# Last stage: the residual addition moved ahead of the gated rows, the statistics behind them, and the last dense products started on half of the turned rows

### What does this kernel compute?

```python
x = x + attn(layernorm(x))      # sign weights, 32 heads, 8 key/value heads
x = x + xattn(layernorm(x))     # rational read, rotary attention, state write, then gated MLP (below)
x = x + ffn(layernorm(x))       # dense 1024x1024 product, bias, and per-batch low-rank adapters

def layer_forward(h, ...):                        # the xattn block
    h = rat_write(h, attention(rat_read(h)))      # first write
    g_in, u_in = rat_read(h)                      # second read
    mlp = silu(g_in @ W0.T) * (u_in @ W1.T)       # gate and up products
    return rat_write(h, mlp, ...)                 # second write

def rat_write(res, y, ...):
    o_d, A_B = y @ wod.T, y @ wab.T + b
    delta = softplus(o_d[..., H:] @ du.T + du_b)
    A_neg = -softplus(A_logit); A_bar = exp(delta * A_neg)
    B_bar = (A_bar - 1) / (A_neg - eps) * B_proj
    return hs * [A_bar, 1] + out * [B_bar, delta * B_skip]

def ffn(x, ...):
    return x @ kernel + bias + (x @ A_eff.T) @ B_eff.T + (x @ A_s.T) @ B_s.T
```

### What was edited?

`add_state` is split in two. The addition of `h_out` into `x1` comes ahead of `gated`; the statistics, now `state_stats`, come behind it. The small operation `low_lo(0, i + 2)`, which prepares the low part of the next tile's write, goes from between addition and statistics to behind the two `bn_stats`. Before the first round, `gated(1, 4)` moves ahead of the statistics of tile 0. In the round that has a dense part alone (round 9), TensorE's first four chunks of the dense product wait for one of the two copies of the turned rows, and the other four for both.

```diff
@@ VectorE
-            def add_state(i, low_next=False):
+            def add_state(i):
                 x1_t = x1[:, ds(i, 1), :].rearrange("p o n -> p (o n)")
                 dve.wait_ge(W["hn_ready"][1], 2 * i + 4)
                 dve.tensor_tensor(x1_t, x1_t, h_out, ALU.add).then_inc(f_step, 1)
-                if low_next:
-                    low_lo(0, i + 2)
+
+            def state_stats(i, low_next=False):
                 wait_apart(dve, (f_step, 5 * i + 1))
                 for h in range(2):
                     dve.bn_stats(st[:, 0, h, :], x1[:, ds(i, 1), h * 512:(h + 1) * 512]).then_inc(f_step, 1)
+                if low_next:
+                    low_lo(0, i + 2)
                 wait_apart(dve, (f_step, 5 * i + 3))
                 dve.bn_aggr(mv[:, 0, :], st[:, 0]).then_inc(f_step, 1)
                 dve.wait_ge(f_step, 5 * i + 4)
@@ VectorE, round_
                     write_end(1, i - 1, h_mid[1 - u], h_out)
+                if second:
+                    add_state(i - 1)
                 if first:
                     gated(i)
                 if second:
-                    add_state(i - 1, first and done != LAST)
+                    state_stats(i - 1, first and done != LAST)
@@ VectorE, ahead of the rounds
             write_end(1, 0, h_0, h_out)
             add_state(0)
             gated(1, 4)
+            state_stats(0)
             run_rounds(dve, round_)
@@ TensorE, round_
                 if dense and second:
                     adapters_in(i)
                 elif dense:
-                    pe.wait_ge(fT_ready, 3 * i - 4)
+                    pe.wait_ge(fT_ready, 3 * i - 5)
@@ TensorE, round_
-                if dense:
+                if dense and not second:
+                    dense_hi(0, range(3, 4))
+                    pe.wait_ge(fT_ready, 3 * i - 4)
+                    dense_hi(0, range(4, KC))
+                elif dense:
                     dense_hi(0, range(3, KC))
```

### What did one profiled run look like?

The page is one execution under the profiler, slowest core; times in us unless marked ns, Lnnn a source line. Parts: engine busy times, 40 slices in busy tenths (PEclk is TensorE's granted clock), DMA queues, the critical chain, the costliest instruction groups (busy, mean ns, idle before and its releaser), DMA issues.

```text
span 890.7 us, 15530 instructions
## 1 busy us (share of the span) xinstructions
PE 802.4 (90%) x5770; PEld 419.9 (47%) x5770; DVE 671.7 (75%) x1410; ACT 455.7 (51%) x880; POOL 288.4 (32%) x294
## 2 busy tenths in 40 slices
PE   4899999999999999799996798877789999999987
PEld 3575442333333333356764332225656656656643
DVE  7875668889898886567776768646689888889861
ACT  5475518767777778123342367554435435444421
POOL 1100007767777778211010046442112222121100
PEclk9999999999999999999998578668989999999998
DMA  8677522323232232201225124512001011010011
GB/s 338 223 247 234 161 84 71 94 71 94 71 93 81 84 93 80 82 26 45 64 85 155 37 69 142 161 51 51 1 1 25 25 49 24 24 47 12 28 34 59
DMA packets 76932, 76.01 MB, mean 85 GB/s; under 512 B 37645, under 2 KB 64157, under 8 KB 76606
## 3 DMA queue, kind: packets, MB, share of 16 engines
q1 hardware_dynamic: 75278, 68.90, 24.9%
q10 hardware_dynamic: 1584, 6.19, 2.1%
HBM read 53.75 MB, written 21.04 MB: 84 GB/s over the span
## 4 chain that ended last, share of the span: by engine, by line
PE 58%; DVE 25%; ACT 6%; issue 5%; POOL 2%; DMA 2%; SPq 1%; DVEq 0%; POOLq 0%; ACTq 0%; PEldq 0%
PE psum L1757 8%; PE psum L2133 5%; PE psum L1843 5%; PE psum L1894 5%; DVE m_neg L1353 4%; PE psum L1951 4%; PE psum L2054 4%; PE psum L1958 3%; PE psum L1883 3%; PE psum L1904 3%; PE psum L2151 3%; PE psum L2027 2%; PE psum L2088 2%; PE psum L2142 2%; ACT region_p L1101 1%
## 5 line engine op out<-in xcount | busy, mean ns | idle before, releaser
L1353 DVE TENSOR_REDUCE m_neg<-psum 128x1 f32<-128x512 f32 x256 | 165.5, 682 | 26.6 <-PE psum L1843 24.6
L955 ACT ACTIVATE region_x<-psum 128x512 f32<-128x512 f32 x256 | 142.7, 597 | 55.9 <-PE psum L1883 54.4
L713 POOL TENSOR_TENSOR region_p<-region_x 128x2048 f32<-128x2048 f32 x32 | 145.2, 4537 | 38.4 <-ACT region_x L955 24.9
L1843 PE MATMUL psum<-ops 96*128 96x512 f16 x256 | 96.4, 384 | 5.9 <-DVE m_neg L1353 5.1
L1883 PE MATMUL psum<-ops 98*128 98x512 f16 x256 | 95.6, 381 | 0.9 <-ACT region_x L955 0.8
L1757 PE MATMUL psum<-region_x,region_w 128*128 128x512 f16 x320 | 73.9, 386 | 1.2 <-ACT region_x L865 1.2
L1894 PE MATMUL psum<-region_x,v_g 128*32 128x512 f32 x512 | 67.8, 604 | 0.0
L1843 PEld LDWEIGHTS psum<-ops 96*128 96x128 f16 x256 | 24.8, 97 | 87.7 <-DVE m_neg L1353 70.0
L2133 PE MATMUL psum<-region_a,c_o 128*128 128x512 f16 x256 | 63.0, 393 | 1.2 <-ACT c_o L1059 1.2
L1951 PE MATMUL psum<-sign_o_all,region_a 128*128 128x512 f16 x256 | 60.2, 387 | 4.0 <-DVE region_p L1436 2.8
L1101 ACT ACTIVATE region_p<-psum 128x512 f32<-128x512 f32 (+2 forms) x96 | 39.1, 462 | 37.9 <-PE psum L2043 37.6
(11 more groups left out here) (265 smaller groups left out, 1598.2 us busy)
## 6 DMA issues: line engine op xcount, KB each, us to landing
ops<-q_scr SPq DMA_DIRECT2D x48, 128.0 KB, 2.5
region_a<-in_x SPq DMA_DIRECT2D x8, 512.0 KB, 8.8
region_a<-in_w_q SPq DMA_DIRECT2D x8, 512.0 KB, 7.9
region_w<-in_kern SPq DMA_DIRECT2D x16, 256.0 KB, 3.0
kern_scr<-region_w SPq DMA_DIRECT2D x32, 128.0 KB, 1.9
region_p<-in_x SPq DMA_DIRECT2D x8, 512.0 KB, 3.6
region_a<-kern_scr ACTq DMA_DIRECT2D x8, 512.0 KB
out<-region_w SPq DMA_DIRECT2D x7, 512.0 KB, 2.6
```

What stands on the lines that cost most here:

```text
L713: pool.tensor_tensor(pair_sum[:, n], prob_a[:, 2 * n], prob_a[:, 2 * n + 1], ALU.add).then_inc(pair_ready, 1)
L955: act.activation(prob_a[:, kt, j, :], psum[:, (0, 4, 5)[(16 * i + n) % 3], :], ACT.Exp, scale=A_SCALE).then_inc(p_ready, 1)
L1353: dve.tensor_reduce(m_neg[:, i % 3, n:n + 1], psum[:, 1 + (16 * i + n) % 3, :], AX_X, ALU.max, negate=True).then_inc(s_max, 1)
L1843: pe.matmul(psum[:, 1 + (16 * i + n) % 3, :], qa_op[u][0:A_MAX, j, qt * P:(qt + 1) * P], k_op[u][0:A_MAX, :], start=True, stop=True).then_ ...
```

### What were the times without the change?

| | |
|---|---|
| median of 3 runs | 888.0 us (885.06 to 889.59) |
| profiled execution | 892.47 us, span 890.7 us |
| PE busy | 802.4 us (90%) |
| DVE busy | 671.7 us (75%) |
| ACT busy | 455.7 us (51%) |
| POOL busy | 288.4 us (32%) |
| mean granted TensorE clock | 0.938 of full speed |

### What happened to the run time?

Run time went down by 0.96%.

The changed kernel takes 882.32 us (median of 20 runs, 874.44 to 888.14), the kernel before 889.62 us (20 runs, 885.06 to 896.15). The ratio is 0.9904, with a 95% interval of 0.9881 to 0.9927: 8.5 us faster, 6.5 to 10.6. The ratio isn't the quotient of the two medians, which differ by 7.3 us (0.9918); that lies inside the interval.

What follows compares the result with a forecast made beforehand. Neither engine was taken to bound alone: the chain runs in a ring, with VectorE's half on the path and 1.31 us spare on TensorE. Savings of 4.5 + 0.9 + 0.5 = 5.9 us gave 882.3 us, range 878.5 to 886.5.

Steps and rivals of the forecast that it cites:

- the low part: In the rounds, the small operation, now behind the statistics, adds perhaps 0.1 us to TensorE's delay.
- VectorE's idle time before tanh's result: Last stage's rounds: VectorE idles 0.86 us waiting for tanh; 0.86 us of the 1.22 us addition becomes free there.
- the gain of a round: Rounds with a gated tile and a state to add: 0.75 us each, six rounds, 4.5 us.
- the later start of the gated rows: In the rounds, 0.36 us of the addition, about 0.4 with its start, delays the gated rows.
- TensorE's spare time as the limit: Before the state's turn: 1.31 us spare less 0.5 us of delays leaves 0.8 us, just about the gain.
- the start of the rounds: Ahead of the rounds, gated rows no longer wait behind the statistics; the first dense turn can start about 0.9 us earlier.
- the last round: Dense products start on the first of two copies that take 1.08 us together: 0.5 us earlier, on the path.

### Why was the prediction right, and which of its terms were off?

The forecast was 882.3 us, and faster by over 0.5% as the likeliest case; 882.32 us was measured, ratio 0.9904 (0.9881 to 0.9927). The mechanism was right, but the agreement of the medians is luck. The forecast took 5.9 us off 888.0 us, which gives 882.1 and not 882.3; the kernel before then measured 889.62 us in 20 runs; and the gain was 7.3 us by the medians, 8.5 us by the ratio. So the gain was put too low, by an amount that the higher start made up for.

Two terms are used below. From round to round the work goes in a ring: ScalarE's tanh, VectorE's gated rows, statistics and next state write, the turn of that state on TensorE, TensorE's products, and the next tanh. The low part is a VectorE operation of 0.28 us that TensorE waits for.

**The main cause: VectorE's idle time before tanh's result was filled, in each round.** The forecast said that the 1.22 us addition into the residual would cover the 0.86 us in which VectorE waits for ScalarE's tanh, and that before the change VectorE's half of the ring set the length of a round. Both held. With the new order in the rounds alone the kernel kept 6.1 us of the 8.5 us (ratio 0.9932, 0.9897 to 0.9967), and a round took 31.7 us instead of 32.6. With the addition put between the two gated operations, so that the 0.86 us stood open again, rounds were 32.3 us and 3.1 of the 4.4 us saved between tanh of round 2 and of round 7 were lost. That kernel's times (ratio 0.9995, 0.9964 to 1.0027) don't settle whether it was still faster than before. That VectorE bound before was shown by leaving out 0.93 us of TensorE's work in a round: TensorE still turned the state at 17.1 us after tanh, right behind VectorE.

**Off: the gain of a round, put at 0.75 us.** From tanh of round 2 to tanh of round 7 it was 4.44 / 5 = 0.89 us in the traces, from 0.46 to 1.25 us in the single rounds. In the sixth such place, behind tanh of round 7, it was 1.04 us. Together that is 5.5 us where the forecast had 4.5.

On VectorE the state's write ended 16.96 - 15.61 = 1.35 us earlier in round 3, not 0.85. The new order gave about 0.92 of it. From the first gated operation to the aggregation of the statistics VectorE saved 1.33 us, 0.11 more than the addition's length; the later start of the gated rows took back 0.41 to 0.43 us (0.32 in the first round), as forecast. The other 0.42 us was left out of the forecast: the last operation of the write (L1614) took 0.96 instead of 1.38 us, because GpSimd's addition now starts behind it. In round 6, where GpSimd has no addition beside it, that operation took 0.96 us before the change too, and that round was 32.15 us long beside 32.57, so this alone was worth 0.42 us there. It doesn't add to the gain of the order, as TensorE set the limit. With 0.42 us more the write would have ended at 16.03 us after tanh, still before TensorE was free (an estimate from these rows; in round 4 it would have been some 0.3 us too late).

**Right: TensorE's spare time as the limit.** The forecast had TensorE delayed by 0.4 us at its next products and 0.1 at the low part, so 0.5 us, and set 1.31 us of spare time against that, 0.8 us left. In round 4, from which the forecast had its rows, the first products behind the gated rows came 0.39 us later (2.81 instead of 2.42 us after tanh) and the product that needs the low part 0.46 us later. The product ahead of the turn came 0.38 to 0.47 us later in the other four rounds, and 0.26 us in round 4. The turn then came at 16.26 instead of 17.10 us after tanh in round 3, 0.84 us earlier and right behind TensorE's own work. With 0.93 us less of that work it moved on to 15.76 us, 0.14 us behind VectorE, and the round from 31.7 to 31.2 us. So TensorE ended the round after the change.

**Nearly missed: the low part.** The forecast gave its move 0.1 us. With the low part put back ahead of the statistics, VectorE waited 1.15 us for it and rounds took 32.9 us, longer than before the change; the times leave that kernel between 0.6% faster and as slow as before (ratio 0.9972, 0.9936 to 1.0008). Placed later than it is, it holds TensorE: with the addition between the gated operations TensorE stood 0.91 us for it. In its place behind the statistics it ends at 741.54 in round 4 of the changed kernel, and TensorE's product that needs it starts at 741.61, with no idle time ahead of it.

**Off: the start of the rounds, put at 0.9 us.** The first dense turn did come 1.05 us earlier, counted from the first addition (8.22 to 7.17 us), but tanh of round 2 only 0.54 us earlier. The clock is at half there in both kernels, and rises again some 11.5 us after that addition in both (by the mean clock of 0.81 in the stretch from 654 to 656 us before, and from 652 to 654 us after). Work that starts earlier spends more of itself at the low clock: the twelve products behind the turn took 5.22 us instead of 4.76.

**Right, but hidden by the clock: the last round, put at 0.5 us.** The dense products started 0.65 instead of 1.14 us after the copies. With this earlier start alone the kernel measured 0.9994 (0.9963 to 1.0024). The two profiled executions differ there by 2.04 us, and the traces tie only 0.5 us of that to the change: with the old wait the same stretch took between 16.99 and 19.80 us in three traces, with the new one between 16.51 and 19.34 us in five. What differed was how long the clock stayed low.

**What stays open.** The parts that the traces tie to the change add up to 0.54 + 4.44 + 1.04 + 0.5 = 6.5 us, against 7.3 us by the medians and 8.5 us by the ratio (6.5 to 10.6). Each run's mean granted clock is on record beside its time. In the 31 runs of the kernel before, a straight line through them falls by 0.44 us for each 0.001 of clock. The changed kernel's 20 runs lie 7.6 us below that line on average, and their mean clock of 0.9414 instead of 0.9396 accounts for another 0.8 us. By the same line the order in the rounds alone is worth 5.4 us (the traces say 5.5), the addition between the gated operations 2.3 us (2.7), the low part put back 0.8 us (0.2), and the last round's wait alone 0.7 us (0.5). These are estimates; single runs lie 1 to 2 us off the line. They leave about 1 us of the changed kernel's gain that no stretch of the traces explains, and it may be chance.

### What carries over to other kernels?

When two engines work in a ring, look for idle time of the one that binds, also where it is short, and put into it an operation that is independent of what is being waited for; then count what comes behind it from start to start (here 1.14 us between operations that need nothing of each other, 1.25 us where one needs the other's result). Before counting the gain, read the idle time of the partner engine at the point where it takes over, and what the change costs that engine: here 1.15 us of idle time on TensorE, with 0.17 us of overlap between products and less a delay of 0.47 us, limited VectorE's 1.35 us to 0.85. And check every small operation that had been hiding its own wait behind the one that moved: a 0.28 us operation put back into its old place made the rounds 32.9 us long, where they had been 32.6 us before the change and 31.7 us with it moved.

### What did the hardware show that was not expected?

**A VectorE addition and a GpSimd addition that meet wait for each other.** VectorE's L1614 (two inputs) took 1.38 us in four of five rounds before the change and 0.96 us in all rounds after it. Before, GpSimd's L798 had started ahead of it, during L1612; it lasted 0.88 to 1.54 us, and ended 0.59 or 0.60 us after L1612's end in each of the four rounds, however early it had started. After, it starts behind L1614, and then L798 is the longer one (1.29 us where L1614 had 0.70 us to go; 0.74 us where it was nearly through). In the kernel with the low part put back, L798 started ahead of L1614 again, and L1614 took 1.36 to 1.38 us in the same four rounds. The kernel before, round 4:

```profile
755.36 1.54 POOL L798 TENSOR_TENSOR v_g<-ops 128x256 f32<-128x256 f32 x1 [3.41 <-DMA ops<-r_scr]
...
756.34 1.38 DVE L1614 TENSOR_TENSOR region_p<-region_p,region_w 128x768 f32<-128x768 f32 x1
```

The changed kernel, round 4:

```profile
751.38 1.29 POOL L798 TENSOR_TENSOR v_g<-ops 128x256 f32<-128x256 f32 x1 [4.66 <-DMA ops<-r_scr]
```

The Trainium skill, SBUF — State Buffer, in the section "SBUF: two separate sides", says that the port pair that VectorE and GpSimd share is "an exclusive lock, not a bandwidth split": of a VectorE operation with two inputs in this memory and a GpSimd operation that reads it, the one that starts first keeps the pair for the whole instruction, and the other waits. These rows agree: L1614 is 0.42 us longer where L798 started first, and L798 ends 0.59 us after L1614 in round 4 of the changed kernel. No experiment moved the GpSimd operation by itself.

**The clock's low stretches.** With 0.74 to 1.31 us of idle time on TensorE before the turn, the clock stayed at 2.4 GHz in the rounds of the kernel before. With 0.93 us of TensorE's work left out these idle times were 1.61 to 2.19 us, and the clock fell to 1.2 GHz in two of five rounds, behind 2.03 and 2.01 us, and each cost 4.2 us (36.8 against 32.6); behind 2.04 and 2.19 us it didn't fall. In the last round, behind an idle time of 1.76 us before the turn and 1.18 us behind it, it was low for about 7 us in one trace and not at all in another (the kernel before, and the one with the new order in the rounds alone). The Trainium skill, TensorE: Matmul & The Clock Gate, Part 1, says that the activity is looked at in windows that run free of the kernel, so that the same program can fall on either side. The spread between these traces agrees with that.
